# Four layers on one core: first batch's q and k placed by TensorE, negated maxima on ScalarE, values of two groups in one bank

**Trace summary.** One profiled execution on the slowest core, in us unless ns is written; L12 is line 12 of the kernel. 1 busy time (PEld: TensorE's weight loads), 2 busy tenths in 40 slices (PEclk: granted clock), 3 DMA queues, 4 the chain that ended last, 5 costly groups with the idle time before them and its releaser, 6 DMA issues. The chain is left out here.

```text
span 3060.5 us, 49109 instructions
## 1 busy us (share of the span) xinstructions
PE 2218.4 (72%) x17438; PEld 1141.8 (37%) x17438; DVE 2053.6 (67%) x3658; ACT 1523.2 (50%) x2979; POOL 1225.4 (40%) x1258
## 2 busy tenths in 40 slices
PE   2899997787488886774746787787524954888886
PEld 0233333455244443553732333333224851323232
DVE  4788885886466664564246989999762237888884
ACT  1677883111255654332436666676311213766775
POOL 3232403343433420233354667776573434332310
PEclk8899997777799998776878888989857976999998
DMA  4311100000212121100850000000015952122110
GB/s 111 95 31 40 28 19 1 1 1 1 42 30 47 30 47 42 33 22 25 287 174 0 1 0 1 1 0 1 0 44 186 303 171 44 29 43 51 34 29 15
DMA packets 132739, 157.54 MB, mean 51 GB/s; under 512 B 20560, under 2 KB 113872, under 8 KB 131888
## 3 DMA queue, kind: packets, MB, share of 16 engines
q1 hardware_dynamic: 123312, 138.48, 17.1%
q0 software_dynamic: 6592, 13.56, 1.3%
q10 hardware_dynamic: 2592, 2.36, 0.6%
HBM read 96.09 MB, written 25.59 MB: 40 GB/s over the span
## 5 line engine op out<-in xcount | busy, mean ns | idle before, releaser
L469 DVE TENSOR_REDUCE a_mx<-banks 128x2 f32<-128x1024 f32 (+3 forms) x768 | 809.9, 1088 | 279.2 <-PE banks L971 138.0
L825 ACT ACTIVATE a_prob<-banks 128x512 f32<-128x512 f32 (+3 forms) x1536 | 745.5, 542 | 354.2 <-PE banks L994 209.0
L1021 PE MATMUL banks<-a_prob,a_vaug 128*32 128x256 f32 (+2 forms) x5632 | 436.5, 391 | 0.2
L962 PE MATMUL banks<-a_Ks,a_Qs 63*128 63x512 bf16 (+3 forms) x1536 | 291.2, 376 | 196.5 <-DMA a_Ks<-a_parts 91.2
L2126 POOL TENSOR_TENSOR m_hc<-m_h,m_cs 128x512 f32<-128x512 f32 x256 | 332.1, 1319 | 132.4 <-DVE m_h L1991 129.1
L994 PE MATMUL banks<-a_Qs,a_Ks 64*128 64x512 bf16 (+3 forms) x1536 | 312.7, 368 | 25.2 <-ACT a_prob L825 15.4
L1991 DVE TENSOR_TENSOR_SCAN m_h<-banks,m_u 128x512 f32<-128x512 f32 x256 | 300.9, 1208 | 21.1 <-issue 21.1
L2274 PE MATMUL banks<-m_hc,kc 128*128 128x512 f32 x512 | 292.9, 657 | 9.6 <-DVE m_yf L2108 8.5
L962 PEld LDWEIGHTS banks<-a_Ks,a_Qs 63*128 63x128 bf16 x1536 | 75.0, 94 | 493.3 <-issue 226.0
L2182 ACT ACTIVATE banks<-m_dt,acoef 128x512 f32<-128x512 f32 x256 | 174.9, 688 | 137.1 <-DVE m_h L1991 136.2
L1021 PEld LDWEIGHTS banks<-a_prob,a_vaug 128*32 128x32 f32 x5632 | 119.5, 110 | 157.1 <-issue 120.9
(11 more groups left out here) (410 smaller groups left out, 4282.4 us busy)
## 6 DMA issues: line engine op xcount, KB each, us to landing
c_wbuf<-in_w2e SPq DMA_DIRECT2D x71, 512.0 KB
b_wbuf<-in_w1e SPq DMA_DIRECT2D x39, 578.0 KB
a_Qs<-a_parts SPq DMA_DIRECT2D x288, 64.0 KB
a_Ks<-a_parts SPq DMA_DIRECT2D x252, 64.0 KB
rows_in<-in_unused SPq DMA_DIRECT2D x1, 4579.5 KB, 16.7
c_yb<-rows_in SPq DMA_DIRECT2D x71, 64.5 KB
a_mixed_in<-rows_back SPq DMA_DIRECT2D x16, 256.0 KB, 4.4
a_Qs<-a_negm SPq DMA_DIRECT2D x192, 2.0 KB
```

The lines of the kernel that those rows point to most:

```text
L469: dve.tensor_reduce(both[:, :, c], m_bank(u)[:, :, 0:keys[c % NT]], AX.X, ALU.max).then_inc(S("m_read"), 1)
L825: act.activation(prob[:, n % DEEP, first_query[kt]:T], s_bank(u)[:, first_query[kt]:T], ACT.Exp, scale=scale).then_inc(S("s_read"), 1)
L962: i = pe.matmul(bank[:, par, 0:keys[j]], Qs[lo:lo + LAST, b % 4, pair, q:q + P], Ks[lo:lo + LAST, b % 4, pair, 0:keys[j]], start=True, sto ...
L1021: i = pe.matmul(V[32 * hl:32 * hl + 32, q0:q1], vaug[:, b % 3, kt, g % NG * GH + hl, :], prob[:, (4 * a + hl) % DEEP, q0:q1], start=kt == ...
```

**Starting point.**

| | before |
|---|---|
| median of 3 runs | 3062.01 us (3060.92 to 3066.42) |
| the profiled execution, its own time | 3062.32 us |
| its span | 3060.5 us |
| PE busy | 2218.4 us, 72% |
| DVE (VectorE) busy | 2053.6 us, 67% |
| ACT (ScalarE) busy | 1523.2 us, 50% |
| POOL (GpSimd) busy | 1225.4 us, 40% |
| L469, the maxima, DVE | 768 of 1088 ns, 809.9 us |
| L825, the exponentials, ACT | 1536 of 542 ns, 745.5 us |
| L962, score products for the maxima, PE idle before them | 196.5 us, most until DMA a_Ks<-a_parts (91.2) |

**Task.**

```
def attention(x, wq, bq, wk, bk, wv, bv, wo, bo):    # B, T, C = 8, 512, 128; H = 16, D = 8
    h = (x - mean(x)) * rsqrt(var(x) + 1e-5)         # layer 0: this twice, with gamma and beta
    q, k, v = (heads(h @ w + b) for w, b in ((wq, bq), (wk, bk), (wv, bv)))   # (B, H, T, D)
    q, k = rope(q), rope(k)                          # layer 1 only
    s = einsum('bhqd,bhkd->bhqk', q, k) / sqrt(D)    # layer 1: causal; layer 3: two corners at -1e9
    return x + einsum('bhqk,bhkd->bhqd', softmax(s), v) @ wo + bo
```

**Change tried.** For batch 0 of each attention no transfers place q and k. VectorE builds 0/1 selection tiles (`select`, lent by half of the probability buffers), scales the first batch's norm, does its rope and makes its three parts; TensorE multiplies the parts by the selections into Sc banks, once for each pair of heads and for q and k, and ScalarE copies the result to Qs or Ks. Clearing the stacked tiles goes from VectorE to GpSimd. The turned maxima go to an Sc bank and ScalarE negates them. The values of two groups share the bank V, the second group in the next nine columns, so that drain, turn and normalization come once for two groups. In the attention with rope, batches begin 108 units ahead and not 104. Batch 1's norm is issued earlier.

```diff
+                lead_in = LEAD_IN + (4 if swapped else 0)
+                early = begin(0) + (20.5 if mixed else 14.0)
...
-                m_at.update({("neg", g): max_at(g + 1, 0) + 0.6 for g in range(NGB)})
-                m_at.update({("oturn", g): 16 * g + 22.2 for g in range(NGB)})
+                m_at.update({("oturn", g): 32 * g + 38.2 for g in range(NGB // 2)})
...
+                s_at.update({("neg", g): max_at(g + 1, 0) + 0.6 for g in range(NGB)})
+                places = [("place", pair, n) for pair in range(H // 2) for n in range(2)]
+                s_at.update({u: 0.1 * i - 28.5 if i < 4 else 2.0 * (i - 4) - 26.6 for i, u in enumerate(places)})
...
+                def vector_first(dve):
+                    link = links["vector"]
+                    yield begin(0) + 1.0
+                    link(dve, dve.memset(select.rearrange("p n i h m -> p (n i h m)").bitcast(F32), 0.0))
+                    for n in range(2):
+                        for term, own in enumerate(TERMS):
+                            i = dve.tensor_copy(
+                                select[:, n, own[n]].rearrange("p h (s c d) -> p h s c d", s=2, d=HD)[:, :, :, term, :],
+                                ident.rearrange("p (s d h) -> p h s d", s=2, d=HD))
+                    i.then_inc(S("selected"), 1)
+                    yield begin(0) + 8.0
+                    dve.wait_ge(S("first_scaled"), 1)
+                    own = small[:, 0, 3 if double else 1, :]
+                    for j in range(NT):
+                        i = dve.tensor_scalar(h[:, j, :], xres[:, 0, j, :], small[:, 0, 2, j:j + 1], own[:, j:j + 1], ALU.add, ALU.mult)
+                    i.then_inc(S("h_ready"), 1)
+                    for n, (name, swap) in enumerate((("q", "qs"), ("k", "ks"))):
+                        yield s_mark((swap if swapped else name, 0)) + 0.2
+                        own, rest = q32[:, n, :], r32[:, n, :]
+                        if swapped:
...
+                        link(dve, dve.tensor_tensor(rest, own, parts[:, 0, n], ALU.subtract))
+                        link(dve, dve.tensor_copy(parts[:, 1, n], rest))
+                        i = dve.tensor_tensor(parts[:, 2, n], rest, parts[:, 1, n], ALU.subtract)
+                        i.then_inc(S("first_parts"), 1)
...
+                    if b:
+                        yield t + 30.0
...
-                        wait_grouped(gp, b)
+                        if b == 1:
+                            s_wait(gp, places[-1])
+                        else:
+                            wait_grouped(gp, b)
                         gp.tensor_copy(parts[:, 0], q32[:, :, :]).then_inc(S("high_ready"), 1)
...
+                def scalar_negs(act):
+                    for g in range(NGB):
+                        u = ("neg", g)
+                        yield s_mark(u)
+                        if g >= 2:
+                            act.wait_ge(S("negmax_placed"), 32 * (g - 1))
+                        s_wait(act, u)
+                        act.activation(negm[:, g % 2, :], s_bank(u)[0:16, 0:P], ACT.Copy, scale=-1.0).then_inc(S("s_read"), 1)
+
+                def scalar_places(act):
+                    for u in places:
+                        _, pair, n = u
+                        yield s_mark(u)
+                        s_wait(act, u)
...
+                        if n:
+                            act.activation(Ks[:, 0, pair, :], s_bank(u), ACT.Identity, bias=last_one[:, 0:1]).then_inc(S("s_read"), 1)
+                        else:
+                            act.activation(Qs[:, 0, pair, :], s_bank(u), ACT.Copy).then_inc(S("s_read"), 1)
...
                 def scalar_values(act):
-                    for g in range(NGB):
-                        yield 16 * g + 20.0
-                        act.wait_ge(S("av_done"), 4 * (g + 1))
+                    for g in range(NGB // 2):
+                        yield 32 * g + 36.0
+                        act.wait_ge(S("av_done"), 8 * (g + 1))
...
-                            if b and g % NG == 0 and c == 0:
+                            if b == 0 and c == 0:
+                                s_done(pe, ("place", pair + 1, 1))
+                            if b and g % NG == 0 and c == 0:
                                 wait_grouped(pe, b + 1)
...
+                def tensor_places(pe):
+                    for u in places:
+                        _, pair, n = u
+                        yield s_at[u]
+                        s_free(pe, u)
+                        if u == places[0]:
+                            pe.wait_ge(S("selected"), 2)
+                        pe.wait_ge(S("first_parts"), n + 1)
+                        for i in range(3):
+                            made = pe.matmul(s_bank(u), select[:, n, i, pair, :], parts[:, i, n, :],
+                                             start=i == 0, stop=i == 2 and not corners)
+                        if corners:
+                            made = pe.matmul(s_bank(u), kb("cornL", 2), kb("cornK" if n else "cornQ", 2), start=False, stop=True)
+                        made.then_inc(S("s_written"), 1)
...
-                                              prob[:, (4 * a + hl) % DEEP, q0:q1], start=kt == 0 and half == 0, stop=kt == NT - 1,
+                                              prob[:, (4 * a + hl) % DEEP, q0:q1], start=kt == 0 and half == 0 and g % 2 == 0,
+                                              stop=kt == NT - 1 and g % 2 == 1,
```

More of the change, by code:

```diff
@@ L76 @@
            ("maxL0", 128), ("maxL1", 128), ("scoreL0", 128), ("scoreL1", 128),
-           ("cornQ", 512), ("cornK", 512), ("maxR0", 64), ("maxR1", 64), ("scoreR0", 64), ("scoreR1", 64)]
+           ("cornQ", 512), ("cornK", 512), ("maxR0", 64), ("maxR1", 64), ("scoreR0", 64), ("scoreR1", 64),
+           ("cornL", 128)]
 def width(pack):
@@ L358, in attention_all @@
                 ro = room("ro", [P, 2, T]) if swapped else None
-                parts = room("parts", [P, 3, 2, T], BF16)
+                parts, last_one = room("parts", [P, 3, 2, T], BF16), room("last_one", [P, 1])
                 h, base = room("h", [P, NT, C]), room("base", [P, 3, NT, C])
@@ L370, in attention_all @@
                     up, down = room("up", [P, 2, P]), room("down", [P, 2, C])
-                mx, negm, rden = room("mx", [P, 2, 16]), room("negm", [16, 2, P], BF16), room("rden", [P, 2, NT, GH])
+                mx, negm, rden = room("mx", [P, 2, 16]), room("negm", [16, 2, P], BF16), room("rden", [P, 2, NT, GH, 2])
+                select = prob[:, DEEP // 2:, :].rearrange("p a t -> p (a t)").bitcast(BF16).rearrange(
+                    "p (n i h m) -> p n i h m", n=2, i=3, h=H // 2)
                 flat = banks.rearrange("p a b t -> p (a b) t")
@@ L452, in wait_grouped @@
                     for n in range(4):
-                        eng.wait_ge(S("grouped_%d" % n), 96 * batches)
+                        eng.wait_ge(S("grouped_%d" % n), 96 * (batches - 1))
                 def value_halves(kt):
@@ L470, in vector_maxima @@
                                               ALU.max).then_inc(S("m_read"), 1)
-                def vector_negs(dve):
-                    for g in range(NGB):
[L474 to L480, removed]
                 def vector_values(dve):
                     link = links["vector"]
-                    for g in range(NGB):
-                        b, own = divmod(g, NG)
+                    for g in range(NGB // 2):
+                        b, own = divmod(g, NG // 2)
                         u = ("oturn", g)
@@ L490, in vector_values @@
                             s_wait(dve, ("oback", b - 1))
[L491 to L496, removed]
+                        o4 = m_bank(u)[:, 0, :].rearrange("p (t h w) -> p t h w", t=NT, h=GH)[:, :, :, 0:2 * (HD + 1)]
@@ new lines, in vector_values @@
+                        o4 = o4.rearrange("p t h (s w) -> p t h s w", s=2)
+                        link(dve, dve.reciprocal(rden[:, g % 2], o4[:, :, :, :, HD]))
+                        for n in range(2):
+                            c0 = own * 64 + n * 32
+                            i = dve.tensor_tensor(onorm[:, :, c0:c0 + 32].rearrange("p t (h d) -> p t h d", h=GH),
+                                                  o4[:, :, :, n, 0:HD],
+                                                  rden[:, g % 2, :, :, n].unsqueeze(3).broadcast_to([P, NT, GH, HD]), ALU.mult)
@@ new lines, in vector_values @@
+                        i.then_inc(S("m_read"), 1)
+                def vector_first(dve):
+                    link = links["vector"]
+                    yield begin(0) + 1.0
+                    link(dve, dve.memset(select.rearrange("p n i h m -> p (n i h m)").bitcast(F32), 0.0))
+                    for n in range(2):
+                        for term, own in enumerate(TERMS):
[13 more added lines that the diff above has]
+                        if swapped:
+                            s_done(dve, (swap, 0))
```

(148 more changed lines are left out.)

19 lines of the change are left out of this document (8 added, 11 removed).

**Outcome.** Faster: a run takes 3.5% less time than it did.

The changed kernel takes 2957.15 us (median of 4, 2949.05 to 2962.15) against 3062.12 us: a ratio of 0.9652 with a 95% interval of 0.9629 to 0.9676, some 105 us less. The forecast was 2960 us.

The account below looks back on a forecast made before the run. TensorE was taken to wait at each attention's start for placing transfers, and the maxima to fill VectorE 39 of 61 us in running batches. 3062 - 67 + 15 - 25 - 25 = 2960 us, range 2920 to 3006 (8 chances in 10).

Parts of the forecast that it names:

- The starts: Start of each attention: placing q and k without the 24 transfers saves about 20, 25 and 22 us, 67 in all.
- What comes back: Early maxima: 12 other placements share TensorE and batch 1's parts wait for the last; 5 us per attention, 15 in all.
- The second attention's lead: Later batches of the second attention: a lead four units longer cuts TensorE's waits for placed parts, about 5 us each, minus 25.
- The running batches: Running batches: VectorE and TensorE lose negations, reciprocals and turns; about 1 us per batch, 24 batches, minus 25 us.
- The rival that was priced at 90 us: Batch 1's transfers, begun some 20 us later, miss its first maximum by 30 us in each attention; slower had chance 0.05.

**Why the prediction came out close, and where it missed.**

The total was forecast 3 us off, and so close by luck: two of its four terms were mis-sized by 12 to 13 us each, in opposite directions. Each term has the forecast sign over the whole program, but not in each attention.

**The starts: 67 us forecast, 54 measured.** The prediction said that without the 24 placing transfers of batch 0 the first maximum starts some 5 us after the first bf16 part, not 25. TensorE's first score product starts 8.4 us after it in the first attention (46.30 - 37.94), 13.0 in the second (757.79 - 744.79) and 9.5 in the third (2477.57 - 2468.08). Two things were not priced. The parts of q need 3.5 us in the first attention before the first placing product can start (41.45 - 37.94), and those of k come after them on one VectorE (ScalarE makes the first part, where there is no rope), so that the emptying of the fourth placement starts 4.1 us after the first was multiplied (45.56 - 41.45). And VectorE must build the selections before the norm, 6.5 us in the first attention (26.25 to 32.77), so that the norm begins 8.3 us after the first statistics (32.68 - 24.4) where GpSimd's began 5.3 after (29.08 - 23.8). Measured from the first statistics, the three starts gained 17.4, 16.1 and 20.9 us.

The second attention was forecast to gain most, as its rope leaves GpSimd; it gained least. There VectorE does the rope as well, k's after q's, so that the placing of k starts 4.1 us after that of q (753.01 - 748.92) and not 2.0 (43.42 - 41.45). Then nine placing products took 4.00 us, at a granted clock of 0.50, the level of 1.2 GHz, after 3.50 us without work; in the first attention nine took 2.10 us, at a granted clock of 1.00:

```profile
43.42 2.10 PE L1060 MATMUL banks<-a_parts,a_prob 128*128 128x512 bf16 x9 [1.16 <-DVE a_parts L535]
...
753.01 4.00 PE L1060 MATMUL banks<-a_parts,a_prob 128*128 128x512 bf16 x9 [3.50 <-DVE a_parts L535]
```

In the third attention the old wait was not that of the placing transfers alone. The last two of them were issued only at 2543.42 us, behind twelve transfers on the same queue that write the terms of the masked corners, once VectorE has cleared the stacked tiles:

```profile
2542.00 1.37 SPq L884 DMA_DIRECT2D a_Ks<-kb  x1
2543.42 2.83 SPq L892 DMA_DIRECT2D a_Qs<-a_parts  x2
```

No run parts the gain of placing from that of the clearing that left VectorE.

**What comes back: 15 us forecast, about 12 by an estimate.** The prediction let batch 1 and the other placements compete with the early maxima. With both batch changes undone and the placed starts kept, the first attention's maxima took 1.8 us longer than before and the third's 7.8; in the second the estimate is the 25.1 us that the lead is worth less the 22.8 that this kernel gained, 2.3. The rival that was priced at 90 us, batch 1's transfers missing their first maximum, did not come: the waits for parts before the score products for the maxima fell from 119.9 to 4.1 us.

**The second attention's lead: 25 us forecast, 25 measured.** With the lead of 104 units alone put back, the kernel took 2979.2 us instead of 2957.15, and the second attention's maxima 395.1 instead of 370.0 us. The size agrees, the working less so. The prediction took some 40 us of waits for parts as left behind the three starts; without the starts' 25.3, 31.4 and 28.7 it was some 34. In the second attention 33.5 of them stood before the change (64.9 less 31.4 at the start), and 13.9 in the changed kernel with the lead alone put back (us, times, longest):

```profile
PE banks L962 <- DMA a_Ks<-a_parts: 64.9, 8, 31.4
...
PE banks L1030 <- DMA a_Ks<-a_parts: 13.9, 7, 2.3
```

Yet with these 13.9 us it took as long as with the batch changes alone, where 30.7 stood (395.1 and 393.8 us). So the time does not follow the waits for parts alone; TensorE's waits for -max (25.2 us against 19.7 with the longer lead) and its mean granted clock (0.90 against 0.94) moved as well, and no run tells their shares.

**The running batches: 25 us forecast, 37 measured, and spread otherwise.** The prediction took 1 us per batch off all 24, counting the busy time of the lost instructions. With both batch changes undone and the starts kept, the maxima of the third attention took 35.5 us longer (462.0 against 426.5), those of the first 9.3 (391.5 against 382.2), and those of the second 8.0 less (362.0 against 370.0). So it is 4.4 us a batch in the third, 1.2 in the first, and a loss of 1.0 in the second. The step that failed was to price an instruction at its busy time in every attention alike. In the third, a negation or a turn of the values also takes one of two M banks that VectorE and TensorE pass to and fro: 44 such turns a batch (32 maxima, 4 negations, 4 turns of values, 4 others) became 38, and TensorE's wait before the turns of the values fell from 2.6 to 0.6 us a batch, its wait before the score products for the maxima from 5.3 to 4.0. That this is the cause is argued from these waits. VectorE's load alone does not tell the first attention from the third: before, it was busy 335 of 390 us in the first and 383 of 454 in the third.

In the second, VectorE already waited 138.0 us for TensorE, so that its lost negations buy nothing there, and moving them costs time: with the negations back on VectorE in all attentions, that one took 358.5 us instead of 370.0, with them back there alone 363.1; and with the values of one group in a bank it took 367.3 with the negations on ScalarE, 362.0 on VectorE. By what path they cost it is not shown. They now take turns of the Sc banks and of ScalarE, but TensorE, busy 337 of 370 us, is the fullest engine there (ScalarE 225), and no run took the bank and the engine apart. Nor did any run split the third attention's gain between the negations and the values beyond this: the negations put back cost 13.8 us there, the values put back 10.9, both 35.5.

The main cause of the 105 us is thus shown in two halves that add up: placing the first batch by TensorE, with the clearing on GpSimd and the longer lead, is worth 69 us alone (2991.87 us), the negations and the shared value bank 35 alone (3025.75 us; each against 3060.96 us for the kernel before, timed beside them).

**Where some of the gain went.** A wait was removed and another took its place: in the second attention TensorE now waits 19.7 us for the transfer of -max, 3.1 before (us, times, longest):

```profile
PE banks L994 <- DMA a_Qs<-a_negm: 3.1, 6, 0.8
...
PE banks L1077 <- DMA a_Qs<-a_negm: 19.7, 8, 3.4
```

Timeline of the changed kernel there:

```profile
888.64 0.25 ACT L897 ACTIVATE a_negm<-banks 16x128 bf16<-16x128 f32 x1
...
889.32 1.42 SPq L971 DMA_DIRECT2D a_Qs<-a_parts  x2
...
890.80 0.44 SPq L998 DMA_DIRECT2D x<-xres  x1
...
891.34 1.27 SPq L971 DMA_DIRECT2D a_Qs<-a_parts  x2
...
892.71 1.39 SPq L1011 DMA_DIRECT2D a_Qs<-a_negm  x2
...
895.64 0.39 PE L1077 MATMUL banks<-a_Qs,a_Ks 64*128 64x512 bf16 x2 [1.70 <-DMA a_Qs<-a_negm]
```

-max is ready at 888.9, but its transfer is issued at 892.7, behind two pairs of placing transfers and a store that share the queue. This wait shows whichever engine negates: 18.1 us in that attention with the negations on VectorE, and 14 to 25 us in each kernel with the placed start. With the batch changes alone, starts and lead as before, it was 11.5, so that the placed start is not its only cause.

**What to carry to other kernels.**

Price a removed instruction by the attention, or stage, it sits in: the same four negations a batch, put back, cost 13.8 us in the third attention and gave back 11.5 in the second, where VectorE had time to spare, and the sum over the program showed next to nothing (2959.39 against 2957.15 us). When small transfers only rearrange a first batch, selecting with a matrix product can shorten the start (16 to 21 us each here), but count what builds the selections and the parts. After a wait on a queue is gone, look at what stands next in that queue.

**What the runs showed of the hardware that was not expected.**

VectorE's casts stretch beside GpSimd's clearing: the twelve casts that build the selections took 3.86 us in the first attention, where GpSimd cleared a tile from 29.91 to 31.71 us, and 2.28 us in the second, where its clearing lay mostly before them; there a cast of a part that began inside another clearing took 1.86 us, and the same cast of the other tensor 0.43. The Trainium skill, page "SBUF — State Buffer", section "SBUF: two separate sides", says that the two engines share one pair of ports as an exclusive lock: of a GpSimd operation and a VectorE operation in a two-port mode, the one that starts first holds the pair for its whole instruction, and the other is blocked. The 1.86 us cast agrees, ending at 746.65, just after the clearing that ended at 746.37. Not every operation stretched: three of VectorE's operations on two tensors, run beside a clearing from 742.83 to 744.63 us, took 0.68 to 0.69 us, as long as those for k with no clearing beside them.
